# Attention: products for the maxima on TensorE tiles of 64 rows by 32 columns, where they were on tiles of 64 rows by 128 columns

### What is the reference?

```python
Bb, Ss, Dd = x.shape                      # 2, 2048, 256
Dh = Dd // H                              # H = 16, Dh = 16
h = _layernorm(x, ln1_g, ln1_b)
q = (h @ Wq).reshape(Bb, Ss, H, Dh)
k = (h @ Wk).reshape(Bb, Ss, H, Dh)
v = (h @ Wv).reshape(Bb, Ss, H, Dh)
scores = jnp.einsum('bqhd,bkhd->bhqk', q, k) / jnp.sqrt(jnp.float32(Dh))
attn = jax.nn.softmax(scores, axis=-1)
ctx = jnp.einsum('bhqk,bkhd->bqhd', attn, v).reshape(Bb, Ss, Dd)
```

### What was edited?

The 128 queries of a job are taken in four pieces of 32 (`COLS` is 32, as in `scores`), each on a tile of 32 columns, for both heads. A job has eight products in place of two, and they write the same buffer. The wait ahead of the job and the signal behind it stay one each.

```diff
-                    for i in range(2):
-                        h = 2 * p + i
-                        ins = pe.matmul(psM[:, n % 2, i, :], qst[par][lead(h), h, QW * qc + P * a:QW * qc + P * a + P],
-                                        kst[par][lead(h), h, QW * c:QW * c + QW], start=True, stop=True)
+                    for r in range(0, P, COLS):
+                        for i in range(2):
+                            h = 2 * p + i
+                            first = QW * qc + P * a + r
+                            ins = pe.matmul(psM[r:r + COLS, n % 2, i, :], qst[par][lead(h), h, first:first + COLS],
+                                            kst[par][lead(h), h, QW * c:QW * c + QW], start=True, stop=True)
                     ins.then_inc(S("max_scores"), 1)
```

### What did one profiled run look like?

How to read it: one execution, slowest core, us unless ns; L and a number is a source line. 1 busy time by engine, 2 the same in 40 slices (tenths; PEclk the granted TensorE clock), 3 DMA queues, 4 the chain that set the end, 5 groups by cost and what they waited for, 6 DMA issues and landing times. The chain is left out here.

```text
span 2656.1 us, 51963 instructions
## 1 busy us (share of the span) xinstructions
PE 2405.0 (91%) x20034; PEld 1253.5 (47%) x20035; DVE 1875.6 (71%) x2485; ACT 1726.9 (65%) x3444; POOL 557.9 (21%) x513
## 2 busy tenths in 40 slices
PE   4699999855999999999999999999966799999993
PEld 2466666531222222222222222222235799999992
DVE  6678888428999999999999999999617422233324
ACT  5467777321888888888888888888831434433333
POOL 2123222122011110110111111101110144334443
PEclk8799999875999999999999999999987899999996
DMA  2022221138121212112212222112035222222224
GB/s 95 8 72 72 79 80 64 64 115 274 22 34 30 42 32 32 34 32 40 41 22 38 40 28 42 25 35 77 8 99 168 80 36 37 38 36 36 36 36 138
DMA packets 127907, 153.82 MB, mean 58 GB/s; under 512 B 26112, under 2 KB 104448, under 8 KB 127456
## 3 DMA queue, kind: packets, MB, share of 16 engines
q1 hardware_dynamic: 113184, 130.93, 19.1%
q0 software_dynamic: 13632, 18.62, 4.3%
q10 hardware_dynamic: 896, 1.57, 0.2%
HBM read 94.57 MB, written 55.84 MB: 57 GB/s over the span
## 5 line engine op out<-in xcount | busy, mean ns | idle before, releaser
L1114 DVE TENSOR_REDUCE part_max<-ps_scores 128x2 f32<-128x1024 f32 x1024 | 1205.0, 1220 | 117.1 <-PE ps_scores L1020 89.3
L1098 ACT ACTIVATE probs<-ps_scores_t 128x512 f32<-128x512 f32 x2048 | 1106.0, 596 | 188.7 <-PE ps_scores_t L1037 126.6
L1050 PE MATMUL ps_ctx<-probs,v_tiles 128*32 128x512 f32 x4096 | 533.4, 595 | 8.5 <-ACT probs L1098 7.3
L1037 PE MATMUL ps_scores_t<-expert_w 99*32 99x512 bf16 (+1 forms) x4096 | 318.1, 384 | 6.5 <-DMA expert_w<-neg_max_rows 6.3
L1037 PE MATMUL ps_scores_t<-q_stack,k_stack 99*32 99x512 bf16 (+1 forms) x4096 | 317.5, 383 | 5.2 <-ACT probs L1098 5.0
L1645 PEld LDWEIGHTS e_up<-e_xT,e_own 128*128 128x128 f32 x2272 | 267.0, 193 | 6.1 <-issue 2.6
L1645 PE MATMUL e_up<-e_xT,e_own 128*128 128x128 f32 x2272 | 267.6, 276 | 2.0 <-ACT e_xT L1683 2.0
L1683 ACT ACTIVATE e_xT<-e_xt,expert_vec 128x128 f32<-128x128 f32 x142 | 57.2, 453 | 319.8 <-PE e_xt L1635 319.8
L1657 PE MATMUL e_down<-expert_w,e_hT 128*128 x1136 | 256.8, 379 | 0.0
L1724 DVE TENSOR_TENSOR e_y_whole<-e_down,expert_b 128x256 f32<-128x256 f32 x71 | 30.1, 424 | 297.5 <-PE e_down L1657 297.5
L1020 PE MATMUL ps_scores<-expert_w 64*128 64x512 bf16 x1024 | 194.8, 404 | 41.0 <-DMA expert_w<-scr_parts 21.5
(11 more groups left out here) (232 smaller groups left out, 2390.9 us busy)
## 6 DMA issues: line engine op xcount, KB each, us to landing
expert_w<-in_W SPq DMA_DIRECT2D x16, 1024.0 KB, 12.1
scr_parts<-qk_parts SPq DMA_DIRECT2D x8, 1536.0 KB, 7.1
expert_w<-scr_parts SPq DMA_DIRECT2D x76, 128.0 KB, 5.7
scr_v_aug<-v_aug SPq DMA_DIRECT2D x8, 1024.0 KB, 4.3
v_tiles<-scr_v_aug SPq DMA_DIRECT2D x32, 256.0 KB, 2.8
k_stack<-scr_parts SPq DMA_DIRECT2D x48, 128.0 KB, 5.2
q_stack<-scr_parts SPq DMA_DIRECT2D x48, 128.0 KB, 5.7
x_in<-in_x SPq DMA_DIRECT2D x8, 512.0 KB, 6.0
```

What stands on the lines that cost most here:

```text
L1037: ins = pe.matmul(psS[c:c + COLS, n % 3, :], kst[par][all_rows(h), h, kt * P + c:kt * P + c + COLS], qst[par][all_rows(h), h, QW * qc:QW * ...
L1050: ins = pe.matmul(psC[32 * h:32 * h + 32, :], vt[:, kt, 32 * h:32 * h + 32], pb[kt % 2][:, h, :], start=(kt == 0), stop=(kt == KT - 1))
L1098: act.activation(pb[kt % 2][:, h, :], psS[:, ring(w, kt, h) % 3, :], ACT.Exp, scale=DH ** -0.5).then_inc(S("ring_read"), 1)
L1114: v.tensor_reduce(pmx[:, 2 * p:2 * p + 2, a, c], psM[:, n % 2], AX.X, ALU.max).then_inc(S("max_read"), 1)
```

### How long did it take before?

| what | value |
|---|---|
| time, median of 3 runs | 2661.6 us (2660.59 to 2663.53) |
| the profiled execution's own time | 2657.86 us |
| its span in the profile | 2656.1 us |
| TensorE, products (PE) | 2405.0 us busy, 91%, 20034 instructions |
| TensorE, weight loads (PEld) | 1253.5 us busy, 47%, 20035 instructions |
| VectorE (DVE) | 1875.6 us busy, 71% |
| ScalarE (ACT) | 1726.9 us busy, 65% |
| GpSimd (POOL) | 557.9 us busy, 21% |
| mean granted clock of TensorE | 0.951 of full speed |

### What happened to the run time?

About level: a run takes 0.5% more time than it did.

The changed kernel takes 2675.59 us (median of 5 runs, 2672.4 to 2676.64) against 2661.3 us before (5 runs beside it): a ratio of 1.005, 95% interval 1.0035 to 1.0064, about 14 us slower. The prediction was 2631 us.

A forecast was written before the change was run, and what follows sets the result against it. TensorE was taken to pace the attention, VectorE 0.18 us a step behind. Of 0.28 us a step lost at shape changes, 0.06 us was to remain as gain: 512 x 0.06 = 31 us, giving 2631 us, range 2590 to 2668.

The forecast's parts named there:

- The gain that was forecast: Attention's 512 steps: 0.06 us a step remains after extra issue and VectorE's waits, 31 us in all.
- Part of the loss comes back, since the columns are now those of the neighbours: Around the jobs' change of tile shape: a third to a half of 0.28 us a step returns; rows still differ.
- 0.05 us are lost between the two jobs: Attention step's two jobs: they take 0.27 and 0.32 us, each only one 0.22 us stream; 0.05 of the 0.28 us lost.
- TensorE paces, and VectorE is 0.18 us behind: Settled attention: TensorE busy 497.50 of 500 us; a step takes 2.545 us, VectorE's two reductions need 2.36 of it.
- Sets of four started almost together, so I count little for the extra products: Jobs of the attention: 6144 added products and as many loads cost little, since sets of four started almost together.
- The side feared, four at a time: Jobs' eight products run four at a time: 0.14 us a step, 72 us more, near 2733 us; slower side's chance 0.16.

### Why was the prediction wrong?

A *job* is the products for 128 queries, 512 keys and two heads, whose maxima VectorE reduces from one of two buffers; the attention has 512 *steps*, each of scores, products with v, scores again and two jobs.

**The main cause.** The gain that was forecast did not come, since the jobs still differ from their neighbours in rows; what came instead is a delay. Each job hands its scores to VectorE 51 ns later: its eight products start over 23 ns where two started over 3, and from the last product to VectorE's start it takes 460 ns where it took 429. That delay lies in a loop. VectorE waits for the first job of a step, reduces two buffers, and TensorE's second job of the next step waits for the buffer of the second reduction (before the change in 290 of 311 steps it starts 57 ns after that reduction ends, after it in 288 of 307 steps 53 ns). So the mean distance between the two jobs grew from 331 to 351 ns, although eight products can follow each other at 226 ns as two can at 225. With VectorE's reductions shortened to 384 of 512 keys, so that this wait is gone, the kernels with two and with eight products took 2648.07 and 2648.1 us, while VectorE still started 50 ns later. That fits the loop, but doesn't prove it alone: with short reductions the exchange with ScalarE paces (2.51 us a step), and it hides the 18 ns a step that eight products then cost TensorE itself around the jobs. No run takes the delay alone away; the loop rests on the start times and on the sum that follows.

**How the sizes add up.** Let the way through VectorE, from the first job of a step to the second job of the next, be D, and TensorE's own way from the second job to the next first one be R. Then the distance between the two jobs is D minus the step, and the step is R plus the distance before it: the two alternate, and on the mean a step is (D + R) / 2. D is first product to reduction, the two reductions (1141 ns from start to start, then 1221 ns), and the way back: 432 + 1141 + 1221 + 57 = 2851 ns before, 483 + 1141 + 1221 + 53 = 2898 after, 47 more. R, the step less the mean distance between its jobs, is 2537 - 331 = 2206 ns before and 2564 - 351 = 2213 after, 7 more (12 more around the jobs, 5 less in the rest). The half of 47 + 7 is 27 ns, as measured (2537 to 2564 ns; over all 512 steps it is 25 ns, or 12.6 us). By this sum 23 or 24 of the 27 ns come through VectorE. R is read from the steps themselves, so what the sum tests is D; and its steps, 2528 and 2556 ns, lie 8 or 9 below the measured ones in both kernels, since the loop doesn't close in every step. With jobs of four products of 64 columns (2669.9 us) the same sum gives (27 + 8) / 2 = 18 ns (D from 462 + 1141 + 1221 + 54 = 2878 ns, R 2555 - 341 = 2214 ns), and the steps grew by 18 ns.

**"Part of the loss comes back, since the columns are now those of the neighbours": wrong.** This was the step that failed: a third to a half of 0.28 us a step was to come back, and nothing did. The loss at a change of the tile's shape was real, but it is all or nothing. Four kernels show it in which all heads lie on the same rows of the array, so that a job streams twice. With jobs of the neighbours' shape, 96 rows by 32 columns, the distances from the last scores to the job (entry) and from its last set to the next scores (exit) were 215 and 216 ns and the kernel took 2723.2 us; with the same number of products of 64 rows by 32 columns they were 317 and 316 ns and 2811.29 us; with 96 rows by 128 columns 320 and 309 ns and 2803.91 us; with both different 320 and 306 ns and 2806.98 us. The rows still differed in the changed kernel, so the whole price stayed: the entry fell from 331 to 324 ns on the mean, and the exit rose from 320 to 339. The Trainium skill, TensorEngine Tiling (Array Packing), section Tiling Modes, says that changing the tiling mode, as against only the tile, drains TensorE. The runs fit that, add the price, 90 to 105 ns, and show that a change of the rows alone is such a change. They don't show the emptying itself: what the traces have is that the loads of the new shape start 2 to 4 ns ahead of their products, where in the kernel of one shape they start 213 to 218 ns ahead.

**"0.05 us are lost between the two jobs": wrong.** That distance was read as TensorE's loss. Its shortest is 225 ns with two products and 226 with eight, the pace of products that follow each other in one shape; what lies above it is the wait for VectorE: 0.05 and 0.16 us in turn (0.27 and 0.38 us from job to job).

**"TensorE paces, and VectorE is 0.18 us behind": half right.** TensorE was busy 497.50 of 500 us and VectorE 465.05, but neither paces alone. Each waits for the other once in most steps, and by the sum above half of a delay on either side is paid. The busy time of the two reductions, 2.36 us, leaves out the ways between the engines: from the first job of a step to the second job of the next it is 2.85 us. Busy shares can't show that; the alternation of 0.27 and 0.38 us in the timeline does.

**"Sets of four started almost together, so I count little for the extra products": not the step that failed.** The forecast kept 0.06 us of a return of 0.09 to 0.14, so it left 0.03 to 0.08 us a step for the extra products and VectorE's waits together; the step grew by 0.027 us in all. With no return, the same allowance would have forecast 17 to 41 us more, an estimate from its own terms. What it lacked is where the price falls: it was 20 ns from first to last product, 31 ns more until VectorE starts, and 19 ns at the exit. The Trainium skill, TensorE: Matmul & The Clock Gate, section Part 3, puts each further tile at about 4 ns of start; here it is 20 ns for six more products, 3.3 each. It also puts 4.7 ns for each tile on the tail of the signal; six more would be 28 ns by it, an estimate, and 31 were measured. With four products of 64 columns it would be 9 ns by it, again an estimate, and 23 were measured, so there the page falls short.

**The side feared, four at a time, didn't come.** All eight products ran side by side. The kernel became slower without it; that it could for another reason, the forecast had not named.

### What carries over to other kernels?

Where TensorE changes between tile shapes in an inner loop, a piece of the shape made alike gives nothing back: count the changes of shape, in rows or in columns, and match both or neither. Before cutting a product into more pieces that run side by side, look who waits for the last of them: the pieces stream for the same time, but the consumer starts later. Where two engines hand a pair of buffers to and fro, read the time from the end of one's work to the start of the other's; a constant 0.05 to 0.06 us in nearly every round says that the loop sets the pace, alone or with another, even if one of them seems to be busy all the time.

### What did the runs show of the hardware that was not expected?

- A change of a tile's rows alone (99 to 64) or of its columns alone (32 to 128) costs TensorE 90 to 105 ns each time, and both at once cost no more: 306 to 320 ns from set to set where sets of one shape follow at 215 or 216. Tiles of 99 and of 96 rows are no change (215 and 216 ns).
- Where the shape stays the same and nothing is waited for, the weight loads of a set start 201 to 218 ns ahead of its products, at a change of shape 2 to 4 ns; a load lasts 88 to 96 ns there.
- From the last product of a job to VectorE's start it took 413 ns with single products of 64 rows by 128 columns, 429 with two side by side, 428 with four of 64 by 32 columns on the same rows, 452 with four of 64 by 64 columns and 460 with eight of 64 by 32, on both halves of the rows.
- With shorter reductions the kernel before gained only 11 us (2658.84 to 2648.07): the next limit, the exchange between TensorE and ScalarE, lay just behind, at 2.51 us a step.
